# Second convolution of a two-layer block: where ScalarE takes the normalisation's logarithm and exponential, behind the squares of their group or behind the trace's squares

## The edit

The call of `rstd` (L980, L985) leaves the start of ScalarE's step, where it served group `n+2`, and stands in the step before, directly behind `squares` of the same group, which is there called `n+3`. Between the two places lay the squares of trace and determinant, the logarithm L1301 and two more squares. The instructions, their number and their waits stay the same. In the new place ScalarE waits there for VectorE's sum of the squares that it has just made.

```diff
             def conv1(st):
-                if st.on(2):
-                    rstd(st, 2, 2, INPUT)
                 if st.on():
                     act.wait_ge(s["vector_did"], v_did(st, "p4"))
                     square(quad, V2)
@@
                     scale_square(st.n + 3)
                 if st.on(3):
                     squares(st, 3, 2, INPUT)
+                    rstd(st, 3, 2, INPUT)
                 if st.on(1):
                     act.wait_ge(s["ahead_did"], ahead_did(st, "d", 1))
                     if st.on():
```

## The computation

```python
x = x + _L0_conv_ref(_ln_c(x), ...)      # two attentions
t = t + _L0_ffn_ref(_ln_t(t), ...)       # experts
x = x + _L1_conv_ref(_ln_c(x), ...)      # the second convolution
t = t + _L1_ffn_ref(_ln_t(t), ...)       # experts

def _ln_c(v, eps=1e-06):
    m = jnp.mean(v, axis=-1, keepdims=True)
    s = jnp.var(v, axis=-1, keepdims=True)
    return (v - m) / jnp.sqrt(s + eps)

def _L1_conv_ref(x_ri, Wf, bf, Wi, bi, Wd, bd, ...):
    forget_gate = jax.nn.sigmoid(x_ri @ Wf + bf + 2.0)
    input_gate = jax.nn.sigmoid(x_ri @ Wi + bi)
    delta = jax.nn.softplus(x_ri @ Wd + bd) * 0.1
    ...
    def step(h_state, _):
        h_r, h_i = h_state
        Ah_r = Ar * h_r - Ai * h_i
        Ah_i = Ar * h_i + Ai * h_r
        return ((fg_r * Ah_r + inp_r, fg_i * Ah_i + inp_i), None)
    (h_r, h_i), _ = jax.lax.scan(step, h0, None, length=16)
```

## Baseline

| | |
|---|---|
| time, median of 3 | 1355.47 us (1349.26 to 1355.78) |
| profiled execution, own time | 1354.55 us |
| its span | 1352.5 us |
| mean granted TensorE clock, share of full speed | 0.909 |
| PE busy | 1064.0 us (79%) |
| VectorE busy | 951.5 us (70%) |
| ScalarE busy | 892.8 us (66%) |
| GpSimd busy | 730.3 us (54%) |

### Its profile

The page is one execution under the profiler, slowest core; times in us unless marked ns, Lnnn a source line. Parts: engine busy times, 40 slices in busy tenths (PEclk is TensorE's granted clock), DMA queues, the critical chain, the costliest instruction groups (busy, mean ns, idle before and its releaser), DMA issues.

```text
span 1352.5 us, 24669 instructions
## 1 busy us (share of the span) xinstructions
PE 1064.0 (79%) x6631; PEld 813.4 (60%) x6693; DVE 951.5 (70%) x1631; ACT 892.8 (66%) x1721; POOL 730.3 (54%) x833
## 2 busy tenths in 40 slices
PE   5999999987998889888968347777777777767735
PEld 4888888876777777777755235444544455444412
DVE  3766666763777777777656566777777777777793
ACT  4666666643788887878877955666666766666640
POOL 4333333332465554555441157787877878777802
PEclk9999999996999898989977757898998989898867
DMA  3222222222344343333339012222222222227410
GB/s 78 50 59 60 62 62 62 62 48 63 71 102 94 85 93 77 90 87 80 71 70 139 19 32 47 48 47 47 51 65 47 47 47 53 63 47 121 76 24 8
DMA packets 331059, 86.29 MB, mean 64 GB/s; under 512 B 325978, under 2 KB 330632, under 8 KB 331016
## 3 DMA queue, kind: packets, MB, share of 16 engines
q1 hardware_dynamic: 329784, 85.13, 29.3%
q0 software_dynamic: 512, 0.53, 0.2%
q10 hardware_dynamic: 720, 0.12, 0.0%
HBM read 60.30 MB, written 25.43 MB: 63 GB/s over the span
## 4 chain that ended last, share of the span: by engine, by line
PE 44%; ACT 25%; POOL 12%; issue 9%; DVE 8%; ACTq 1%; DMA 1%; POOLq 0%; DVEq 0%
PE bank L745 9%; PE bank L724 8%; PE bank L691 3%; ACT L1113 3%; PE bank L734 3%; ACT L1112 3%; PE bank L710 3%; POOL zone L619 2%; POOL zone L588 2%; PE bank L655 2%; PE bank L917 2%; PE bank L701 2%; PE bank L902 2%; POOL zone L517 2%; ACT zone L1278 2%
## 5 line engine op out<-in xcount | busy, mean ns | idle before, releaser
L524 POOL TENSOR_TENSOR zone<-zone 128x512 f32<-128x512 f32 x128 | 135.5, 1059 | 215.4 <-ACT zone L985 208.6
L517 POOL TENSOR_TENSOR zone<-zone 128x512 f32<-128x512 f32 x128 | 137.4, 1073 | 87.1 <-DVE zone L1387 70.8
L534 POOL TENSOR_TENSOR zone<-zone 128x512 f32<-128x512 f32 x64 | 81.3, 1270 | 189.0 <-DVE zone L1422 189.0
L724 PE MATMUL bank<-zone 64*128 64x128 f32 x1024 | 150.4, 288 | 12.1 <-issue 6.8
L655 PE MATMUL bank<-ident,zone 128*128 128x128 f32 x384 | 64.2, 293 | 109.6 <-POOL zone L524 104.3
L724 PEld LDWEIGHTS bank<-zone 64*128 64x128 f32 x1024 | 125.7, 190 | 37.5 <-issue 37.5
L745 PE MATMUL bank<-zone 128*128 128x64 f32 x1024 | 132.7, 287 | 10.3 <-ACT zone L1037 10.3
L1399 DVE TENSOR_REDUCE zone<-zone 128x8 f32<-128x512 f32 x128 | 87.2, 681 | 71.7 <-ACT zone L975 71.5
L745 PEld LDWEIGHTS bank<-zone 128*128 128x128 f32 x1024 | 130.3, 206 | 11.3 <-ACT zone L1037 11.3
L975 ACT ACTIVATE zone<-zone 128x512 f32<-128x512 f32 x128 | 80.3, 628 | 77.7 <-POOL zone L517 77.5
L655 PEld LDWEIGHTS bank<-ident,zone 128*128 128x128 f32 x384 | 46.1, 148 | 120.9 <-POOL zone L524 82.0
(11 more groups left out here) (224 smaller groups left out, 2702.1 us busy)
## 6 DMA issues: line engine op xcount, KB each, us to landing
zone<-in_x SPq DMA_DIRECT2D x192, 128.0 KB, 2.4
zone<-x_d SPq DMA_DIRECT2D x128, 128.0 KB, 2.4
head_d<-zone SPq DMA_DIRECT2D x64, 128.0 KB, 2.0
zone<-head_d SPq DMA_DIRECT2D x64, 128.0 KB, 2.5
x_d<-zone SPq DMA_DIRECT2D x64, 128.0 KB, 2.1
out<-zone SPq DMA_DIRECT2D x64, 128.0 KB, 2.2
zone<-in_L_ffn_weight SPq DMA_DIRECT2D x8, 512.0 KB
A<-in_L_ffn_weight SPq DMA_DIRECT2D x4, 512.0 KB
```

The costliest lines, as they stand in the source:

```text
L517: nc.gpsimd.tensor_tensor(flat(r.dst[m]), flat(r.src[m]), across(r.stats[m][:, 1, :]), ALU.subtract)\
L524: nc.gpsimd.tensor_tensor(flat(r.dst[m]), flat(r.dst[m]), across(r.stats[m][:, 4, :]), ALU.mult)\
L724: mm = nc.tensor.matmul(psS[h][:, q * P:(q + 1) * P], xT[m][r, c], yT[m][r, c], start=False, stop=q == HALF - 1)
```

## On the chip

The edit saved 4.5% of the run time.

| | before | after |
|---|---|---|
| time, median | 1355.62 us (1349.26 to 1361.44) | 1295.59 us (1283.95 to 1300.96) |
| profiled execution's span | 1352.5 us | 1294.2 us |
| mean granted TensorE clock | 0.909 | 0.904 |

The ratio is 0.9547, 95% interval 0.9469 to 0.9624: 60 us less. Only the second convolution was touched.

The account below looks back on a forecast made before the run. The prediction took GpSimd's wait for ScalarE's 1/sqrt to close each turn of the second convolution; 30 x (15.35 - 13.5) = 55 us less gave 1300 us, range 1280 to 1328.

Parts of the forecast that it names:

- The step that GpSimd's wait closed the turn: Second convolution: GpSimd waits 3.18 us per 15.35 us turn before its multiply, for ScalarE's late 1/sqrt, which closes a loop.
- That not all of the 3.18 us would come back: Second convolution: turn estimated at 13.5 us instead of 15.35 us, 55 us less over 30 turns.
- Why it would not: GpSimd (12.0 us busy per turn) and VectorE (11.9) hand work to each other; turns with lower TensorE clock leave gaps.
- That 1/sqrt would be ready well before GpSimd needs it, at no cost to ScalarE: ScalarE's logarithm and exponential run at about 1010.6 to 1011.1, before the determinant at 1012.28, so its wait costs nothing.
- its strongest way to a slower kernel: VectorE falls behind GpSimd; the trace's squares wait for its sum and 0.5 us of 1/sqrt: 15 us more, 1371 us; slower 0.04.

## Afterwards

### Why the prediction was right

The main cause of the 60 us, stated outright: before the change GpSimd stood still for 3.18 us of every 15.35 us turn of the second convolution, until ScalarE had worked through the trace's squares and only then made the 1/sqrt of a sum that had long been ready. This closed a loop from GpSimd's determinant over ScalarE back to GpSimd: in a turn at TensorE's full clock, 12.25 us of GpSimd's work without a wait for another engine and 2.84 us of waiting make up the 15.09 us. The change takes 1/sqrt out of it: the wait fell to 0.09 us, the turn to 13.32 us, and 29 turns x 2.03 us = 59 us.

- **The step that GpSimd's wait closed the turn: right, and shown for most turns.** With ScalarE untouched and only GpSimd's multiply moved behind four products that did not need it, the wait fell to 0.04 us, the turn to 14.01 us and the time to 1317.45 us, about two thirds of the gain. With 1/sqrt made half-way, behind the trace's logarithm, the wait was 2.12 us, the turn 14.40 us, the time 1330.1 us. Six of the 29 turns before took about 16 us instead of 15.0 to 15.4; in the one looked at TensorE, with its clock lowered in part, closed the turn, and with three of its matmuls per turn left out these six were gone.
- **A cause that the prediction did not name, that ScalarE reaches its square for VectorE sooner: a minor share.** With two idle instructions of the same length in the old place the changed kernel took 1302.51 us, with a turn of 13.60 us: 0.28 of the 2.03 us on average, and 0.47 us among the turns in which TensorE's clock was lowered in part.
- **That not all of the 3.18 us would come back: right in size.** The estimate was a turn of 13.5 us and 55 us in all; measured were 13.32 us and 60 us. The 13.5 us were a judgement and not added up from terms, so that they came out this close is in part luck. GpSimd's idle 3.09 us less before the multiply became 0.82 us of waiting for ScalarE's gates and 0.1 to 0.2 us of longer work, which leaves about 2.1 us.
- **Why it would not: right in kind.** The prediction named two reasons: GpSimd and VectorE, both busy for 12 us, hand work to each other, and TensorE has the lower clock in some turns. Both show, but the first leaves out ScalarE. At TensorE's full clock the shortest turn of the changed kernel that recurs took 12.55 us, closed by a chain from the determinant over ScalarE's squares, VectorE and ScalarE's gates back to GpSimd. In most turns (22 of 28) the clock fell to its lower level for a part, and they took 13.37 us on average, against 12.93 us for the six at full clock; in the stretch looked at, TensorE's row ran without a gap from the transposes to the determinant's matmuls and then waited for ScalarE's copy (59.2 / 29 = 2.0 us per turn over the stage). With the gates' bias matmuls (three of 0.38 us per turn) left out of the changed kernel, the shortest turn that recurs still took 12.57 us, those with the lower clock in part 13.04 us on average, and the mean turn fell to 12.99 us. The time, 1281.91 us, is 14 us lower, but not clear of the scatter between executions. With the same matmuls left out of the kernel before, the turn fell only from 15.35 to 15.19 us.
- **That 1/sqrt would be ready well before GpSimd needs it, at no cost to ScalarE: missed, with little effect here.** From the timeline of before it should have come about 1.2 us before the determinant. In the shorter turn VectorE's sum comes later against GpSimd, and in the turn looked at 1/sqrt was ready 0.03 us ahead. ScalarE now waits 41.6 / 30 = 1.39 us per turn for that sum. This is the beginning of the mechanism that the prediction gave as its strongest way to a slower kernel: the trace's squares held up behind a late sum. It stayed just short of costing much: 3 of 30 multiplies waited at all, and in 21 turns the trace's squares still waited for the determinant.

### What to carry to other kernels

When an engine idles once per turn and always for the same releaser, follow the releaser back: if its input was ready microseconds before, it stands in the wrong place of its own engine's queue, and the wait can be had by reordering alone, on either of the two engines. It pays nearly one for one, and only down to the next limit, so count the busy time per turn of every engine, and look also for an engine whose program order makes one long row; here that was TensorE, not the busiest engine: 11.5 us busy in a turn of 13.6 us in which its clock was lowered in part. Where turns differ in the clock, compare turns at a like clock: the mean over all of them showed 0.28 us for the two idle instructions, where the turns with a lowered clock showed 0.47 us. A move that brings an instruction forward puts a wait into its engine's queue: check in the shorter turn, not in the old one, whether its input still comes ahead of what stands behind it.

### What the runs showed of the hardware

The denser turn made single instructions longer. VectorE's first product (L1603 before, L1602 after; both inputs in SBUF) went from a mean of 784 to 1016 ns, and GpSimd's multiply L524 from 1043 to 1240 ns, its determinant product with Amag from 722 to 885 ns, while the product with A, at 989 ns before, fell back to 727 ns. The overlap of VectorE's product with GpSimd's work moved with the seam.

```profile
L1603 DVE SCALAR_TENSOR_TENSOR bank<-zone 128x512 f32<-128x512 f32 x25 | 19.6, 784 | 0.0
```

```profile
L1602 DVE SCALAR_TENSOR_TENSOR bank<-zone 128x512 f32<-128x512 f32 x29 | 29.5, 1016 | 0.0
```

```profile
L524 POOL TENSOR_TENSOR zone<-zone 128x512 f32<-128x512 f32 x28 | 34.7, 1240 | 2.2 <-ACT zone L985 1.1
```

(Groups of instructions by shape, 812 to 1200 us before and for VectorE after, 816 to 1200 us for GpSimd after: busy us, mean ns.) In the seam that the timeline after the change shows, VectorE's product starts at 1011.99 under GpSimd's determinant, which ends at 1012.58, and ends 0.57 us later at 1013.15; GpSimd's multiply starts at 1012.70 and ends at 1014.04, 0.89 us after VectorE's product. In the seam before the change, where each started with the other engine between two instructions or at rest, the product took 0.69 us and the multiply 1.04 us. So the later one was longer each time: the product by 0.47 us, for 0.59 us of overlap, and the multiply by 0.30 us, for 0.45 us. By the Trainium skill, page "SBUF — State Buffer", section "Who interferes with whom", a VectorE instruction with two SBUF inputs contends with a GpSimd instruction that reads SBUF, and the later one is blocked until the first is done; the trace agrees that the later one is held up, but by less than the whole overlap. No run here took this collision away by itself.
